# Cross-attention and a mixture of encoder layers: the last pair's softmax sums inverted in place and divided in halves of tokens

### What is the reference?

```python
def _encoder_layer(x, iw, ib, ow, ob, l1w, l1b, l2w, l2b, n1w, n1b, n2w, n2b):
    qkv = x @ iw.T + ib                      # 16 heads of 16 features
    q, k, v = ...
    scores = jnp.einsum('bhqd,bhkd->bhqk', q, k) / scale
    attn = jax.nn.softmax(scores, axis=-1)
    o = jnp.einsum('bhqk,bhkd->bhqd', attn, v).transpose(0, 2, 1, 3).reshape(b, s, d)
    o = o @ ow.T + ob
    x = _layernorm(x + o, n1w, n1b)
    ff = jax.nn.relu(x @ l1w.T + l1b) @ l2w.T + l2b
    return _layernorm(x + ff, n2w, n2b)
x = x + cross_attention(layernorm(x), ctx)
h = layernorm(x)
# gate: top 2 of 4 experts per batch, softmax weights
x = x + sum(weight[b, e] * encoder_layer_e(h[b]))
```

### Which lines change?

In the last pair alone, VectorE takes the reciprocal of a whole group as it lies in `o_raw` (features as well, whose inverses nothing reads) into `qk32`, which is free by then: 128x512 for group 2 inside the last iteration, two halves of 128x256 for group 3 after it. The sums' partitions go from there to `rz` by one transfer for group 2 and two for group 3; `z_turned`, `rz_turned` and the scratch tensor are left out for chunk 1. ScalarE's copy out of PSUM, the division, the high part and the low part of chunk 1 are done in halves of 256 tokens, with semaphores of their own, and TensorE waits for a half at tiles 0 and 2. Of `rows`, four of the six vectors are loaded in the last iteration, the other two after it.

```diff
--- before.py
+++ after.py
@@ -891,6 +891,10 @@
         acc_ready, stored = sem("acc_ready"), sem("stored")
         var_ready, rstd_ready = sem("var_ready"), sem("rstd_ready")
         dve_step = sem("dve_step")
+        last_inverted, rows_rest_in = sem("last_inverted"), sem("rows_rest_in")
+        last_rz_in = [sem(f"last_rz_in{k}") for k in range(3)]
+        last_o_sb = sem("last_o_sb")
+        last_o_ready, last_o_high, last_o_low = sem("last_o_ready"), sem("last_o_high"), sem("last_o_low")
 
         def in_order(pair_iteration):
 
@@ -959,10 +963,14 @@
                                      qk_parts[rows_of, r, q:k + 1:k - q, :].bitcast(F32)).then_inc(stack_in[g], DMA)
 
             def gather_o(n, g):
-                sp.wait_ge(o_sb, n * GROUPS + (g + 1))
+                if n == PAIRS - 1 and g == 3:
+                    sp.wait_ge(last_o_sb, 2)
+                else:
+                    sp.wait_ge(o_sb, n * GROUPS + (g + 1))
                 row = 64 * (g % 2)
                 sp.dma_start(o_flat[row:row + 64, g // 2, :], o_raw[0:P:2, g % 2, :]).then_inc(o_moved[g % 2], DMA)
-                turn_sums(n, g)
+                if not (n == PAIRS - 1 and g >= 2):
+                    turn_sums(n, g)
 
             def turn_sums(n, g):
                 if n * C + g // 2 - 1 > 0:
@@ -1107,15 +1115,26 @@
                 gather_o(i, 2)
                 if left > 1:
                     shift_rows(i + 1, 0)
+                else:
+                    sp.dma_start(rows[:, 0:3, :], whole(dram["rows"], e_here)[:, 0:3].to_broadcast(
+                        [P, 3, D])).then_inc(rows_in, DMA)
+                    sp.dma_start(rows[:, 5:6, :], whole(dram["rows"], e_here)[:, 5:6].to_broadcast(
+                        [P, 1, D])).then_inc(rows_in, DMA)
+                    sp.wait_ge(o_ready, i * C + 1)
+                    sp.wait_ge(last_inverted, 1)
+                    sp.dma_start(rz[0:64, :], qk32[1:P:2, 0, :]).then_inc(last_rz_in[0], DMA)
 
             def main():
                 in_order(iteration)(sp)
                 e_last = expert_of(PAIRS - 1)
                 gather_o(PAIRS - 1, 3)
+                for half in range(2):
+                    cols = slice(half * D, half * D + D)
+                    sp.wait_ge(last_inverted, half + 2)
+                    sp.dma_start(rz[64:128, cols], qk32[1:P:2, 1, cols]).then_inc(last_rz_in[half + 1], DMA)
                 sp.wait_ge(acc_ready, (PAIRS - 1) * T)
-                load_rows(e_last)
-                inverses_out(PAIRS - 1, 1)
-                inverses_back(PAIRS - 1, 1)
+                sp.dma_start(rows[:, 3:5, :], whole(dram["rows"], e_last)[:, 3:5].to_broadcast(
+                    [P, 2, D])).then_inc(rows_rest_in, DMA)
                 for k in range(4):
                     load_w_2(e_last, k)
                 for t in range(T):
@@ -1213,11 +1232,15 @@
             def project(i, t):
                 if t == 0:
                     pe.wait_ge(w_out_in, i * DMA)
-                    pe.wait_ge(o_high, i * C)
+                    pe.wait_ge(o_high, i * C - (i == PAIRS))
+                if i == PAIRS and t % 2 == 0:
+                    pe.wait_ge(last_o_high, t // 2 + 1)
                 bank = slot(i, PROJ + t)
                 for a, b in SPLIT:
                     if t == 0 and a == 1:
-                        pe.wait_ge(o_low, i * C)
+                        pe.wait_ge(o_low, i * C - (i == PAIRS))
+                    if i == PAIRS and t % 2 == 0 and a == 1:
+                        pe.wait_ge(last_o_low, t // 2 + 1)
                     for c in range(C):
                         last = pe.matmul(bank[:, 0:D], act_parts[:, a, c, t * P:(t + 1) * P], w_out[:, b, c, :],
                                          start=(c == 0 and (a, b) == (0, 0)), stop=(c == C - 1 and (a, b) == SPLIT[-1]))
@@ -1361,8 +1384,13 @@
             def of_last_pair(i, s):
                 if s == 0:
                     o_high_part(i - 1, 0)
-                if s == 9:
+                if s == 9 and i < PAIRS:
                     o_high_part(i - 1, 1)
+                if s == 9 and i == PAIRS:
+                    for half in range(2):
+                        cols = slice(half * D, half * D + D)
+                        act.wait_ge(last_o_ready, half + 1)
+                        act.copy(act_parts[:, 0, 1, cols], o_flat[:, 1, cols]).then_inc(last_o_high, 1)
                 for k in TURN_Y_STEPS.get(s, ()):
                     if k == 0:
                         turned_y_high(i, k)
@@ -1414,7 +1442,13 @@
 
             def main():
                 in_order(iteration)(act)
-                take_o(PAIRS - 1, GROUPS - 1)
+                act.wait_ge(pv_mm, PAIRS * (STEPS // 2))
+                for k in range(2):
+                    act.wait_ge((o_moved if k == 0 else z_moved)[1], (PAIRS * 2 - 1) * DMA)
+                act.wait_ge(o_low, (PAIRS - 1) * C)
+                for half in range(2):
+                    cols = slice(half * D, half * D + D)
+                    act.copy(o_raw[:, 1, cols], o_bank[:, cols]).then_inc(last_o_sb, 1)
                 for s in range(STEPS):
                     of_last_pair(PAIRS, s)
 
@@ -1447,7 +1481,7 @@
 
             def add_out_bias(n):
                 pool.wait_ge(x2_in, (n + 1) * DMA)
-                pool.wait_ge(rows_in, (n + 1) * DMA)
+                pool.wait_ge(rows_in, (n + 1) * DMA + (n == PAIRS - 1) * DMA)
                 pool.tensor_tensor(x2[:], x2[:], rows[:, 5, :].unsqueeze(1).to_broadcast([P, T, D]),
                                    ALU.add).then_inc(x2b_ready, 1)
 
@@ -1502,7 +1536,11 @@
                 in_order(iteration)(pool)
                 o_low_part(PAIRS - 1, 0)
                 add_out_bias(PAIRS - 1)
-                o_low_part(PAIRS - 1, 1)
+                for half in range(2):
+                    cols = slice(half * D, half * D + D)
+                    pool.wait_ge(last_o_high, half + 1)
+                    pool.tensor_tensor(act_parts[:, 1, 1, cols], o_flat[:, 1, cols], act_parts[:, 0, 1, cols].bitcast(F32),
+                                       ALU.subtract).then_inc(last_o_low, 1)
                 for t in range(3):
                     inverse_root(PAIRS - 1, t)
                 add_lin2_bias(PAIRS, 0)
@@ -1597,6 +1635,8 @@
             def second_begin(i, t):
                 n, rt = i - 1, r[:, t % 2, :]
                 dve.wait_ge(y1b_ready, n * T + (t + 1))
+                if t == 0 and i == PAIRS:
+                    dve.wait_ge(rows_rest_in, DMA)
                 bank = slot(i, FF + t)
                 dve.tensor_tensor(rt, bank[:, 0:D], y1[:, t, :], ALU.add).then_inc(slot_taken[bank_of(FF + t)], 1)
                 dve.wait_ge(slot_taken[bank_of(FF + t)], slot_count(i, FF + t))
@@ -1626,10 +1666,24 @@
             def of_last_pair(i, s, before):
                 if s == 0 and i > 1:
                     second_end(i - 1, T - 1, False)
-                if s == 4:
+                if s == 4 and i < PAIRS:
                     invert_sums(i - 1, 1)
-                if s == 8:
+                if s == 8 and i < PAIRS:
                     divide(i - 1, 1)
+                if i == PAIRS and s == 0:
+                    for half in range(2):
+                        cols = slice(half * D, half * D + D)
+                        dve.wait_ge(last_o_sb, half + 1)
+                        dve.reciprocal(qk32[:, 1, cols], o_raw[:, 1, cols]).then_inc(last_inverted, 1)
+                if i == PAIRS and s == 8:
+                    for k in range(2):
+                        dve.wait_ge(o_moved[k], PAIRS * 2 * DMA)
+                    dve.wait_ge(last_rz_in[0], DMA)
+                    for half in range(2):
+                        cols = slice(half * D, half * D + D)
+                        dve.wait_ge(last_rz_in[half + 1], DMA)
+                        dve.tensor_tensor(o_flat[:, 1, cols], o_flat[:, 1, cols], rz[:, cols],
+                                          ALU.mult).then_inc(last_o_ready, 1)
                 for k in TURN_Y_LOW.get(s, ()):
                     y1T_low_part(i, k)
                 for t in FIRST_BEGIN.get(s, ()):
@@ -1664,6 +1718,9 @@
                         invert_sums(i, 0)
                     if s == 28:
                         divide(i, 0)
+                    if s == 28 and left == 1:
+                        dve.wait_ge(o_sb, i * GROUPS + 3)
+                        dve.reciprocal(qk32[:, 0, :], o_raw[:, 0, :]).then_inc(last_inverted, 1)
 
             def main():
                 in_order(iteration)(dve)
```

### What did one profiled run look like?

The page is one execution under the profiler, slowest core; times in us unless marked ns, Lnnn a source line. Parts: engine busy times, 40 slices in busy tenths (PEclk is TensorE's granted clock), DMA queues, the critical chain, the costliest instruction groups (busy, mean ns, idle before and its releaser), DMA issues.

```text
span 1825.8 us, 29249 instructions
## 1 busy us (share of the span) xinstructions
PE 1677.3 (92%) x10064; PEld 1007.6 (55%) x10064; DVE 1336.0 (73%) x2270; ACT 986.7 (54%) x1548; POOL 637.9 (35%) x596
## 2 busy tenths in 40 slices
PE   7999998887899999999999899999999998999977
PEld 2666665542464656465655555555656464645446
DVE  4899998765768676767777777777686877686724
ACT  3444444344565656556565566665656565656542
POOL 1455544610233333323243333333333233333234
PEclk9999999977999999999999999999999999999887
DMA  2455555755657575656566655657565667573431
GB/s 88 173 191 203 180 188 210 187 136 118 143 134 168 135 184 122 161 140 179 126 164 139 155 133 156 164 127 176 147 167 137 140 155 172 122 169 81 161 103 37
DMA packets 152871, 272.72 MB, mean 149 GB/s; under 512 B 24356, under 2 KB 63908, under 8 KB 150436
## 3 DMA queue, kind: packets, MB, share of 16 engines
q1 hardware_dynamic: 152740, 271.04, 57.1%
HBM read 164.54 MB, written 46.66 MB: 116 GB/s over the span
## 4 chain that ended last, share of the span: by engine, by line
PE 55%; DVE 16%; DMA 13%; issue 6%; ACT 5%; SPq 2%; POOL 2%; ACTq 0%; DVEq 0%; POOLq 0%
PE b_shared L1263 10%; DMA z_turned<-o_raw 8%; PE b_shared L1247 7%; PE b_st L1194 7%; PE b_o L1209 7%; DVE neg_max L1562 6%; PE a_bank L301 5%; PE b_max L1172 5%; PE a_scores L275 4%; DMA stack<-shift 2%; ACT prob_b L1396 2%; PE b_shared L1222 2%; DMA z_scratch<-rz_turned 1%; PE b_shared L1156 1%; PE b_shared L1146 1%
## 5 line engine op out<-in xcount | busy, mean ns | idle before, releaser
L1562 DVE TENSOR_REDUCE neg_max<-b_max 128x2 f32<-128x1024 f32 x507 | 620.3, 1223 | 288.7 <-PE b_max L1172 283.8
L1396 ACT ACTIVATE prob_b<-b_st 128x1024 f32<-128x1024 f32 x512 | 526.2, 1028 | 475.7 <-PE b_st L1194 474.5
L1446 POOL TENSOR_TENSOR rstd_b<-var_eps_b,minus_half 128x1 f32<-128x1 f32 x128 | 91.3, 713 | 564.2 <-DVE var_eps_b L1568 564.2
L1194 PE MATMUL b_st<-stack 49*128 49x512 f32 x1024 | 261.2, 506 | 23.8 <-DMA stack<-shift 13.8
L1209 PE MATMUL b_o<-prob_b,v_aug 128*32 128x512 f32 x2048 | 281.2, 622 | 0.1
L1172 PE MATMUL b_max<-stack 48*128 48x512 f32 x1014 | 232.5, 454 | 39.6 <-DVE neg_max L1562 36.7
L1194 PEld LDWEIGHTS b_st<-stack 49*128 49x128 f32 x1024 | 98.4, 187 | 240.8 <-ACT prob_b L1396 109.1
L1439 POOL TENSOR_TENSOR hid_parts<-hid_full,hid_parts 128x512 fp32r<-128x512 f32 x128 | 169.1, 1322 | 153.0 <-ACT hid_full L1380 153.0
L1263 PE MATMUL b_shared<-w,hid_parts 128*128 128x256 f32 x1536 | 202.3, 286 | 5.7 <-DVE act_parts L1593 4.8
L1263 PEld LDWEIGHTS b_shared<-w,hid_parts 128*128 128x128 f32 x1536 | 188.7, 191 | 23.0 <-issue 21.7
L1172 PEld LDWEIGHTS b_max<-stack 48*128 48x128 f32 x1014 | 99.0, 191 | 99.4 <-DVE neg_max L1562 82.0
(11 more groups left out here) (126 smaller groups left out, 2085.2 us busy)
## 6 DMA issues: line engine op xcount, KB each, us to landing
stack<-qk_parts SPq DMA_DIRECT2D x384, 128.0 KB, 5.7
w_a<-w_scratch SPq DMA_DIRECT2D x32, 1024.0 KB, 5.7
w<-w_scratch SPq DMA_DIRECT2D x64, 512.0 KB, 5.5
w_scratch<-w_parts SPq DMA_DIRECT2D x48, 512.0 KB, 3.7
w_b<-w_scratch SPq DMA_DIRECT2D x16, 1024.0 KB, 6.8
w_full<-in_w_all SPq DMA_DIRECT2D x48, 256.0 KB, 3.9
rows<-in_rows SPq DMA_DIRECT2D x16, 768.0 KB, 5.3
x2T_scratch<-x2T_parts_a SPq DMA_DIRECT2D x8, 1024.0 KB, 4.4
```

The costliest lines, as they stand in the source:

```text
L1194: last = pe.matmul(st_banks[:, k, :], k_stack[stack_rows(h, 1), h // 2, kc * P:(kc + 1) * P], q_stack[stack_rows(h, 1), h // 2, :], start= ...
L1396: act.activation(prob[:, s % RING, :, :].rearrange("p n q -> p (n q)"), st_banks[:].rearrange("p n q -> p (n q)"), ACT.Exp).then_inc(prob_ ...
L1562: dve.tensor_reduce(neg_max[:, g, qc, half:HG:2], max_banks_of(n, m)[:], X, ALU.max, negate=True).then_inc(max_done, 1)
```

### How long did it take before?

| | |
|---|---|
| time, median of 3 runs | 1829.85 us (1821.75 to 1830.94) |
| the profiled execution | 1827.56 us, span 1825.8 us |
| busy share of the span | PE 92%, VectorE 73%, ScalarE 54%, GpSimd 35% |
| the chain that ended last | PE 55%, VectorE 16%, DMA 13%, issue 6%, ScalarE 5% |
| mean granted TensorE clock | 0.963 |

### What was expected?

The prediction took the last pair's serial tail, where the projection waits for the inverted sums, as what the change shortens: first tile done at 1774.5 instead of 1781.39, 6.9 us saved from 1829.85, so 1823 us, range 1817.5 to 1828.

### What happened to the run time?

Run time stayed within half a per cent, down by 0.41%.

The kernel after takes 1817.53 us (median of 18 runs, 1813.69 to 1823.96), the kernel before 1825.82 us over as many (1821.03 to 1830.94; its first three runs had given 1829.85). The ratio is 0.9959, 95% interval 0.9946 to 0.9971, so 5 to 10 us less. The forecast was 6.9 us less, 1823 us.

A forecast was written before the change was run, and what follows sets the result against it.

The forecast's parts named there:

- The main cause: Last pair's tail: nothing left to overlap, so the projection waits on one chain of inverting, spreading and dividing.
- The forecast sum: Tail between last attention product and projection: all steps together save 6.9 us, with everything after merely shifted.
- One transfer instead of three: Inverted sums go straight to their rows, without the scratch tensor (3.98 us for the way back); price, a longer reciprocal.
- The reciprocal: VectorE in the tail: 6.1 ns an element, so 1.7 us for 256 and 3.3 for 512, the latter in slack.
- The transfer: First half's inverted sums to their rows: some 2.4 us, from the first transfer's 2.17 and its issue, landing at 1772.0.
- The division: VectorE's division of half a tile after the transfer: 0.4 us, taken as half of a whole tile's.
- The last steps: End of the first half's chain: split of half a tile 0.7 us, then last products 0.8, ending at 1774.5.
- The vectors in parts: Loading the rows in parts takes GpSimd's bias addition off the wait; no size given.
- The clock: TensorE before the projection: an idle gap of some 6 us is still likely to let the clock fall.
- The way to slower: Reciprocals 3.4 us a half, transfers twice 3.98: first tile about 1785 us, time 1833; chance of slower 0.05.
- The absolute time: Whole kernel: from 1829.85 us to about 1823, range 1817.5 to 1828.

### Why the gain came as forecast, and where terms of the sum were off

**The main cause.** TensorE has nothing left to do between the end of the last pair's attention and its projection, and the change shortens the chain of waits between the two from 14.24 to 7.50 us, measured from the copy of the last group out of PSUM to the first addition behind the projection. These 6.74 us are the gain that the traces show: what follows takes 44.3 us before and 44.6 after, and the whole kernel lost 5 to 10 us (ratio 0.9959, 0.9946 to 0.9971). The forecast sum was 6.9 us. Of the 6.74 us, the direct way of the inverted sums brings 2.77 alone; the other 3.97 come from the halves of tokens and the early vectors together.

**One transfer instead of three.** It was forecast that the direct way to the rows would pay for a longer reciprocal. It does: with the direct route alone, without halves and with the six vectors in one load, the chain took 11.47 us, 2.77 less than before. The one transfer left is also smaller than the old way back from the scratch tensor, 128 KB instead of 256, since the third group's inverses have gone ahead in the last iteration; what the size alone brings was not tried. The load in parts, put into the kernel before by itself, moved the old chain little (13.81 us), and the halves with the old route were not tried.

**The reciprocal.** The forecast was 1.7 us for 256 elements and 3.3 for 512, from the 253 ns of 16 elements and the 547 of 64. Measured were 1.72 and 3.35 us. VectorE was forecast free 0.66 us behind the start of the copy, and began the inversion 0.55 behind it. The 512 elements of the third group did fit into its slack: the last norm of the pair before starts 2.57 us ahead of the copy in both traces.

**The transfer: a term over-sized.** The forecast was 2.4 us for the first half, from a transfer "of the size of the first", 2.17 us, and its issue. Measured were 1.92. The two are not of one size: the first one moved 8 KB, and half a group of inverses is 64 KB. So that the term came so near is in part luck.

**The division: a term under-sized.** The forecast was 0.4 us for half a tile, and 0.72 was measured. GpSimd's bias addition was still running until 1768.51, and the division, started at 1768.07, ended at 1768.79, 0.28 us behind it. With that addition moved ahead, and so over before the division, the division took 0.42 us. The second half's division was held in the same way, 0.72 us, by GpSimd's split of the first half, and was not waited for.

**The last steps: a wrong path.** The forecast ended the chain with the split of half a tile (0.7 us) and then the last two products (0.8). With halves the split is over at 1770.03 and holds nothing: the six products of the first tile run without a gap from 1769.48 to 1771.11, at the lower clock, and the chain goes to them straight from the copy of the high part, which ends at 1769.22. From there to the end of the products it is 1.9 us, 0.4 more than the two terms.

The three errors, 0.5 us too much and 0.3 and 0.4 too little, nearly cancel: the end of the first tile's products came 7.40 us behind the start of the copy, for 7.26 forecast (the steps as listed add up to 7.06). That the total fits so closely is luck.

**The vectors in parts: the right sign, no size, and half of the way.** The forecast said that they take the bias addition off the wait, gave them no number, and let the halves stand for themselves. The runs show that the two need each other. With the direct route, the halves bring 0.04 us while the six vectors are one late load (11.47 to 11.43 us), the early vectors bring 1.08 without the halves (11.47 to 10.39), and both together 3.97 (11.47 to 7.50). So the forecast sum holds only with the early vectors, which it did not price: without them the direct way and the halves save 2.81 us (14.24 to 11.43). The late load costs two things. It is 768 KB in the queue ahead of the inverted sums, whose transfer then takes 4.10 us instead of 1.92; a spare load of the same size that nothing waits for brought back just that, 4.08 us, and 1.88 us in the chain. And GpSimd's addition comes so late that the division runs beside it and takes 2.47 us instead of 0.73. With whole tokens the reciprocal of 3.35 us let the load get ahead, so that the first cost did not show (2.57 us with the late load, 2.55 without it); with halves it came due, and took all that the halves gave.

On the second cost the Trainium skill, page "SBUF — State Buffer", section "SBUF: two separate sides", says that a VectorE operation with two SBUF inputs and a GpSimd operation that reads SBUF contend for one shared pair of ports, which whoever starts first keeps for the whole instruction while the other is blocked. The traces agree: a norm that started 0.13 us behind GpSimd's addition took 2.49 us instead of 0.48. A reciprocal of 512 elements, with one input, took 3.35 us beside a GpSimd split and 3.35 with GpSimd idle.

**The clock.** It was forecast that the shorter gap would still let it fall, and it did. TensorE idles 5.84 us instead of 12.10 ahead of the projection, and the granted clock is again 0.50 in the stretch behind it, the lower of the levels 1.2 and 2.4 GHz. It came back some 13.5 us behind the first addition in both traces. So the work behind the gap ran as long at the lower level as before, and the clock has no part in the gain.

**The way to slower.** The forecast's way to a slower kernel, reciprocals of 3.4 us a half and a transfer of twice 3.98 us, was said to put the first tile at about 1785 us and the time at 1833. Its own steps put that tile at about 1781.6, no later than the 1781.39 before, so the 1833 does not follow from them. Neither condition came: a half took 1.72 us and its transfer 1.92.

**The absolute time.** The forecast took 6.9 us off 1829.85, the median of three runs, and said 1823. Over 18 runs the kernel before takes 1825.82 us, 4.0 less, so that most of the distance from 1823 to the 1817.53 measured is the baseline. The range, 1817.5 to 1828, holds the time by 0.03 us, which is luck where single runs differ by 10.

### What carries over to other kernels?

In a serial tail, count the transfers in the chain first: a longer computation in place (here 1.67 us for half of a group, the rest hidden) was cheaper than two trips through a scratch tensor. Cutting the tail into halves paid here only once nothing else was due in the same place: look for loads issued ahead of the short transfer in its queue, and for additions on GpSimd beside the step that the halves make critical. Where the change is smaller than the spread of runs, compare a marked stretch of the traces instead of the times.

### What did the runs show of the hardware?

- In these traces a VectorE operation with two inputs from SBUF stands still while an addition or a split of GpSimd that began before it runs, and shows the wait as its own duration: a division of 128x256 took 0.42 us alone, 0.72 and 2.47 beside the addition, and ended 0.28 us behind it; one of 128x512 took 0.69 alone and 1.77 beside it, and ended 0.55 us behind it.
- A transfer of 64 KB, 64 rows of 1 KB, took 1.92 us with no load ahead of it and 4.08 to 4.10 us when issued about 1 us behind a load of 768 KB.
- The reciprocal of VectorE costs 6.4 ns an element of a partition ((3349 - 1720) / 256), where a multiplication of two operands costs about 1.1 ((690 - 420) / 256).
